# Four chained layers on one core: masking by chunk, and one-time steps moved into the turn tables

**Profile.** How to read it: one execution, slowest core, us unless ns; L and a number is a source line. 1 busy time by engine, 2 the same in 40 slices (tenths; PEclk the granted TensorE clock), 3 DMA queues, 4 the chain that set the end, 5 groups by cost and what they waited for, 6 DMA issues and landing times.

```text
span 168.9 us, 5533 instructions
## 1 busy us (share of the span) xinstructions
PE 137.8 (82%) x2180; PEld 109.3 (65%) x2180; DVE 127.6 (76%) x439; ACT 94.3 (56%) x206; POOL 75.9 (45%) x260
## 2 busy tenths in 40 slices
PE   6959995799695988999998796864959648889893
PEld 4659872687574766867987575653847336569792
DVE  0486289999996899996239466997897989999701
ACT  3599826199993362527899995462451121373160
POOL 2185006057776113002777877888851331312300
PEclk9975557699999699999999999997896995999999
DMA  6999100000000000000000000000000000000102
GB/s 158 311 400 334 36 2 0 4 2 6 4 0 4 4 0 4 2 0 0 0 4 2 4 0 4 8 0 8 4 8 0 2 4 0 0 2 4 61 1 62
DMA packets 4490, 6.11 MB, mean 36 GB/s; under 512 B 688, under 2 KB 3920, under 8 KB 4208
## 3 DMA queue, kind: packets, MB, share of 16 engines
q1 hardware_dynamic: 3728, 5.47, 9.4%
q10 hardware_dynamic: 736, 0.30, 0.7%
HBM read 5.24 MB, written 0.52 MB: 34 GB/s over the span
## 4 chain that ended last, share of the span: by engine, by line
PE 42%; DVE 29%; ACT 14%; issue 7%; DMA 5%; SPq 1%; POOL 0%; DVEq 0%; POOLq 0%
ACT kx L475 6%; DMA w1s<-in_w 5%; PE bank L960 4%; PE bank L928 4%; PE bank L995 4%; PE bank L986 4%; PE bank L971 4%; PE bank L855 3%; PE bank L930 3%; DVE xm L662 3%; DVE st L625 2%; DVE xm L666 2%; ACT kx L489 2%; PE bank L862 2%; PE bank L894 2%
## 5 line engine op out<-in xcount | busy, mean ns | idle before, releaser
L284 POOL COPY vb<-vS 32x64 f32<-32x64 f32 x192 | 47.3, 246 | 29.1 <-DVE vS L671 17.0
L363 POOL TENSOR_TENSOR rstd<-var,half 128x2 f32<-128x2 f32 x16 | 11.6, 728 | 30.1 <-DVE var L637 18.6
L475 ACT ACTIVATE kx<-bank,kbias,cst 128x160 f32<-128x160 f32 (+1 forms) x48 | 20.9, 526 | 0.0
L494 ACT ACTIVATE pr<-bank,col 128x256 f32<-128x256 f32 x32 | 13.2, 474 | 12.1 <-PE bank L995 12.1
L971 PE MATMUL bank<-cst,pr 128*128 128x128 f32 x96 | 15.9, 305 | 4.9 <-ACT pr L485 2.7
L489 ACT ACTIVATE kx<-bank 128x512 f32<-128x512 f32 x24 | 13.5, 607 | 10.3 <-PE bank L971 10.2
L465 ACT ACTIVATE qT<-bank,bqs 128x256 f32<-128x256 f32 x16 | 7.6, 476 | 17.5 <-PE bank L930 17.5
L971 PEld LDWEIGHTS bank<-cst,pr 128*128 128x128 f32 x96 | 11.7, 154 | 7.1 <-ACT pr L485 4.3
L960 PE MATMUL bank<-kx,qT 32*32 32x80 f32 (+1 forms) x768 | 12.8, 247 | 4.0 <-issue 1.7
L485 ACT ACTIVATE pr<-pr 128x320 f32<-128x320 f32 (+1 forms) x24 | 11.8, 538 | 4.8 <-DVE pr L706 4.8
L960 PEld LDWEIGHTS bank<-kx,qT 32*32 32x32 f32 x768 | 9.4, 103 | 6.8 <-issue 3.6
(11 more groups left out here) (168 smaller groups left out, 330.6 us busy)
## 6 DMA issues: line engine op xcount, KB each, us to landing
adjs<-in_adj SPq DMA_DIRECT2D x1, 1408.0 KB, 11.1
w1s<-in_w SPq DMA_DIRECT2D x1, 1152.0 KB, 7.6
w3s<-in_w SPq DMA_DIRECT2D x1, 1024.0 KB, 9.4
w2s<-in_w SPq DMA_DIRECT2D x1, 512.0 KB, 10.1
out<-xres SPq DMA_DIRECT2D x4, 128.0 KB, 1.8
xin<-in_x ACTq DMA_DIRECT2D x2, 128.0 KB, 3.1
xin<-in_x SPq DMA_DIRECT2D x2, 128.0 KB, 2.7
rowb<-in_rows SPq DMA_DIRECT2D x1, 256.0 KB, 10.5
```

What stands on the lines that cost most here:

```text
L284: return eng.tensor_copy(vb[buf(a)][c][S * r:S * r + S, :, b4, :, DH * r:DH * r + DH], src[:, :, :, DH * r:DH * r + DH])
L363: pool.tensor_tensor(rstd[c][:, :], var[c][:, :], half[:, :], ALU.pow).then_inc(rstd_done[c], 1)
L475: last = act.activation(kx[i][c][:, :, r, 0:kn], b_hi[c][:, 0:CB * kn].rearrange("p (b k) -> p b k", k=kn), ACT.Identity, bias=kbias[:, a, ...
L494: act.activation(hid[c][:, i, :], quarter[(i + 2) % 4][c], ACT.Gelu, bias=colof(name, i)).then_inc(gelu_done[c], 1)
```

**Starting point.**

| what | value |
|---|---|
| time, median of 3 runs | 171.63 us (171.18 to 172.83) |
| the profiled execution: its time, its span | 170.66 us, 168.9 us |
| busy: PE, DVE, ACT, POOL | 137.8, 127.6, 94.3, 75.9 us |
| 10 to 20 us: PE busy, DVE busy, ACT busy, granted clock | 9.55, 5.28, 10.00 us, 0.52 |
| 20 to 28 us | 6.75, 6.34, 4.00 us, 0.53 |
| 36 to 45 us | 7.66, 8.96, 8.76 us, 1.00 |
| 45 to 60 us | 12.55, 12.95, 8.43 us, 0.89 |
| 60 to 80 us | 18.29, 18.51, 10.05 us, 1.00 |
| 80 to 100 us | 18.27, 10.59, 18.62 us, 1.00 |
| clearing of one chunk on ACT (L434, L435, L436), mean | 1,039 + 504 + 399 ns |

**Task.**

```python
# layer 0: a mask of the features of each batch, drawn by weighted selection
score = mean(x over S); key = cond ** (1 / score)          # (32, 128)
sel = key >= 64th largest key of the batch
alpha = sum(score) / sum(score where sel)
x = x * ((sel & (cond < 0.9)) * alpha)[:, None, :]
# layer 1: transformer block, modulated by cond
c6 = silu(cond) @ Wc + bc                                  # shifts, scales and gates
xm = layernorm(x) * (1 + sc) + sh
x = x + g * (softmax(q(xm) @ k(xm).T per head) @ v(xm) @ Wo + bo)      # 16 heads of 8
x = x + g2 * (gelu(modulated layernorm(x) @ W1 + b1) @ W2 + b2)
# layer 2: two graph attentions over the first 20 rows, with a bias from the edge labels
self_feat = [x, cond or 0] @ W_self.T + b_self
x = x + relu(self_feat + gat(self_feat, adj) + gat(self_feat, adj.T))
# layer 3: block with one head, rmsnorm, scale and shift from cond @ film_w + film_b
x = x + softmax(Q @ K.T / sqrt(128)) @ V @ proj_w + proj_b
x = x + gelu(film(rmsnorm(x)) @ mlp_w1 + b) @ mlp_w2 + b
```

**Change tried.** The masking of a chunk becomes the first stage of each chunk on TensorE and VectorE. The products for the last layer, the film products, their evictions, the copies of selT, the clearing of the second set of buffers, and on GpSimd the bias sums and half of the flags become shared steps. The load of w1 is split in two, the film products write another bank, the clock-keeping products ahead of the mask go from 2, 2 and 2 to 3 and 7, and the 3 behind it go. Some waits are dropped or moved to the first user. All four tables are new.

```diff
-    "pe": [("turn_x0", 0), ...
+    "pe": [("mask", 0), ("turn_x0", 0), ...
-    "dve": [*_parts("stats0", 2), ("apply0", 0), ...
+    "dve": [("mask", 0), *_parts("stats0", 2), ("apply0", 0), ...
-SHARED = {"dve": [("qself", 0), *(step for c in range(NC) for step in _parts(f"edge{c}", 5))]}
+SHARED = {"pe": [("last", 0), ("films", 0)],
+          "act": [("last", 0), ("films", 0), *_parts("selT", PARTS), *_parts("zero", NC)],
+          "dve": [("qself", 0), *(step for c in range(NC) for step in _parts(f"edge{c}", 5))],
+          "pool": [("bout", 0), ("bvp", 0), *_parts("flags", NC)]}
 TURNS = {
-    "pe": "0310002111 0022112333 2201003310 2202201120 ...
-    "act": "0001112220 3310030122 1122033231 3300001111 2222001000 ...
-    "dve": "20312310s0 3s01302131 ss0s2s210s 1001220312 212s03s303 ...
-    "pool": "0312001001 2223211333 0123000001 ...
+    "pe": "0213s0s102 0011232120 3330112332 0000110031 ...
+    "act": "ssssss0010 2112233300 10013110s2 2323231s23 000011101s ...
+    "dve": "0020212013 1203310s12 12s3ss03s3 1s2s302100 3101133200 ...
+    "pool": "s02s1s3000 231s110332 132201231s ...
...
-            sp.dma_start(w1s[:, :], w1).then_inc(ld_w1, 16)
+            sp.dma_start(w1s[:, 0:W1AT["wq"]], w1[:, 0:W1AT["wq"]]).then_inc(ld_wc, 16)
             sp.dma_start(cst[:, :], consts).then_inc(ld_const, 16)
+            sp.dma_start(w1s[:, W1AT["wq"]:W1N], w1[:, W1AT["wq"]:W1N]).then_inc(ld_w1, 16)
...
-            for c in CH:
-                act.memzero(vb[1][c][:, :, :, :, 0:R * DH])
-                act.memzero(pr2[c][:, :, :, :, NONGT:])
-                last = act.memzero(p3[c][:, :, :, :])
-            last.then_inc(zeroed, 1)
...
+                elif name == "last":
+                    act.wait_ge(l3w_mm, 1)
+                    act.activation(wvp[:, :], a_lo[2][:, 0:D], ACT.Copy)
+                    act.activation(qself[:, :], a_lo[2][0:B, D:2 * D], ACT.Copy)
+                    act.activation(bvp[:, :], a_hi[2][:, 0:D], ACT.Copy).then_inc(l3w_act, 1)
+                elif name == "films":
+                    act.wait_ge(films_mm, 1)
...
+                elif name == "selT":
+                    act.wait_ge(ld_selT, 16)
+                    act.activation(selTb[B * i:B * i + B, :], selT[:, :], ACT.Copy).then_inc(selTb_done, 1)
+                elif name == "zero":
+                    act.memzero(vb[1][i][:, :, :, :, 0:R * DH])
+                    act.memzero(pr2[i][:, :, :, :, NONGT:])
+                    act.memzero(p3[i][:, :, :, :]).then_inc(zeroed, 1)
...
-            for c in CH:
-                dve.wait_ge(turned[c], turned_at["mask"])
-                dve.tensor_tensor(xres[c][:, :, :], b_lo[c].rearrange("p (t d) -> p t d", d=D),
-                                  xin[c][:, :, :], ALU.mult).then_inc(x_ready[c], 1)
...
+                if name == "mask":
+                    dve.wait_ge(turned[c], turned_at["mask"])
+                    dve.tensor_tensor(xres[c][:, :, :], b_lo[c].rearrange("p (t d) -> p t d", d=D),
+                                      xin[c][:, :, :], ALU.mult).then_inc(x_ready[c], 1)
...
-            keep_clock(a_lo[3], 2)
+            keep_clock(a_lo[3], 3)
 
             pe.wait_ge(silu_done, 1)
-            pe.wait_ge(ld_w1, 16)
+            pe.wait_ge(ld_wc, 16)
...
-            keep_clock(a_lo[3], 2)
-            pe.wait_ge(ld_w3, 16)
-            for k in range(4):
-                last = pe.matmul(a_hi[1][:, B * k:B * (k + 1)], w3of(("film1", "film2")[k // 2], k % 2),
-                                 condc[:, :], start=True, stop=True)
             last.then_inc(mods_mm, 1)
-            keep_clock(a_lo[3], 2)
+            keep_clock(a_lo[3], 7)
 
             pe.wait_ge(ld_selT, 16)
             pe.wait_ge(mask_done, 1)
-            for c in CH:
-                for t in range(T):
...
-            keep_clock(a_lo[3], 3)
             pe.wait_ge(ld_const, 16)
...
+                if name == "mask":
+                    for t in range(T):
+                        g = T * c + t
+                        last = pe.matmul(b_lo[c][:, P * t:P * t + P], selT[:, P * g:P * g + P], cmask[:, :],
+                                         start=True, stop=True)
+                    last.then_inc(turned[c], 1)
+                elif name == "last":
+                    pe.wait_ge(ld_cols, 16)
+                    pe.wait_ge(ld_w2, 16)
+                    pe.wait_ge(ld_w3, 16)
...
```

More of the change, by code:

```diff
@@ L63 @@
 STAGES = {
-    "pe": [("turn_x0", 0), *_parts("qkv0", 3), *_parts("scores0", T), *_parts("turn0", PAIRS), *_parts("values0", 2),
+    "pe": [("mask", 0), ("turn_x0", 0), *_parts("qkv0", 3), *_parts("scores0", T), *_parts("turn0", PAIRS), *_parts("values0", 2),
            ("yt0", 0), ("wo0", 0), ("res0", 0),
@@ L74 @@
             *_parts("exp2", PAIRS), *_parts("turn2", PAIRS), *_parts("qkv3", 2), ("exp3", 0), *_parts("up1", 4)],
-    "dve": [*_parts("stats0", 2), ("apply0", 0), *_parts("mod0", 2), ("v0", 0), *_parts("soft0", PAIRS + 2),
+    "dve": [("mask", 0), *_parts("stats0", 2), ("apply0", 0), *_parts("mod0", 2), ("v0", 0), *_parts("soft0", PAIRS + 2),
             *_parts("values0", 2), ("gate0", 0), ("res0", 0),
@@ L244, in build @@
          silu_done, mods_mm, mods_done, pool_chain, l3w_mm, l3w_done,
-         inverse, bqs_done, mcol_done, part_done, band_set, zeroed, selTb_done, l3w_act, spin_set, lnr_done) = (sem(n) for n in (
+         inverse, bqs_done, mcol_done, part_done, band_set, zeroed, selTb_done, l3w_act, spin_set, lnr_done,
+         films_mm, films_done, ld_wc) = (sem(n) for n in (
              "const_set", "score_mm", "score_in", "clip_set", "ln_done", "keys_done", "dve_step",
@@ L248, in build @@
              "l3w_mm", "l3w_done", "inverse", "bqs_done",
-             "mcol_done", "part_done", "band_set", "zeroed", "selTb_done", "l3w_act", "spin_set", "lnr_done"))
+             "mcol_done", "part_done", "band_set", "zeroed", "selTb_done", "l3w_act", "spin_set", "lnr_done",
+             "films_mm", "films_done", "ld_wc"))
         (turned, qkv_mm, logits, pt_mm, pv_mm, up_mm, down_mm, one_mm,
@@ L364, in inverse_root, with set_flags @@
                 pool.wait_ge(rstd_done[c], n + 1)
+            def set_flags(a, c):
+                flags = vb[a][c][:, :, :, :, R * DH:].rearrange("p t b j r -> p (t b j) r")
+                return pool.tensor_copy(flags, band[:, MEMBERS:MEMBERS + R].unsqueeze(1)
+                                        .to_broadcast([P, T * BT * J, R]))
             pool.wait_ge(bqs_done, 1)
             for c in CH:
[L368 to L371, removed]
+                last = set_flags(0, c)
             last.then_inc(const_set, 1)
[L374 to L377, removed]
+            pool.wait_ge(const_set, 1)
             def stage(name, i, c):
@@ L407, in stage @@
                     pool.wait_ge(pool_add[c], add_at["both"])
+                elif name == "bout":
+                    pool.wait_ge(ld_rows, 16)
+                    chain(pool.tensor_tensor(bout[:, :], rowb[:, 0, :], rowb[:, 1, :], ALU.add))
+                elif name == "bvp":
+                    pool.wait_ge(ld_rows, 16)
+                    pool.wait_ge(l3w_act, 1)
+                    pool.tensor_tensor(bvp[:, :], bvp[:, :], rowb[:, 2, :], ALU.add).then_inc(l3w_done, 1)
+                    pool.wait_ge(l3w_done, 1)
+                elif name == "flags":
+                    set_flags(1, i).then_inc(const_set, 1)
+                    pool.wait_ge(const_set, i + 2)
             for name, i, c in turns("pool"):
@@ L427, in _ @@
             for c in CH:
-                act.memzero(vb[0][c][:, :, :, :, 0:R * DH])
+                last = act.memzero(vb[0][c][:, :, :, :, 0:R * DH])
+            last.then_inc(zeroed, 1)
             act.wait_ge(inverse, 1)
@@ L441, in _ @@
             for k in range(6):
-                act.activation(mods[:, k, :], a_lo[1][:, B * k:B * k + B], ACT.Identity, bias=mcol[:, k:k + 1])
-            for k in range(4):
-                last = act.activation(films[:, k, :], a_hi[1][:, B * k:B * (k + 1)], ACT.Identity,
-                                      bias=mcol[:, 6 + k:7 + k],
-                                      scale=colof(("n1w", "n2w")[k // 2]) if k % 2 == 0 else 1.0)
-            last.then_inc(mods_done, 1)
[L449 to L456, removed]
+                last = act.activation(mods[:, k, :], a_lo[1][:, B * k:B * k + B], ACT.Identity,
+                                      bias=mcol[:, k:k + 1])
+            last.then_inc(mods_done, 1)
             def evac_qkv(a, part, c):
@@ L492, in gelu @@
                 name = ("b11", "b13")[m]
-                act.wait_ge(up_mm[c], MLP // 2 * m + i // 2 + 1)
+                if i % 2 == 0:
+                    act.wait_ge(up_mm[c], MLP // 2 * m + i // 2 + 1)
                 act.activation(hid[c][:, i, :], quarter[(i + 2) % 4][c], ACT.Gelu,
@@ L518, in stage @@
                         .then_inc(act_in[c], 1)
+                elif name == "last":
[5 more added lines that the diff above has]
```

(66 more changed lines are left out.)

**Outcome.** The edit saved 3.1% of the run time.

The changed kernel takes 166.96 us (165.53 to 167.34, four runs) against 172.06 us for the kernel before in the same comparison: a ratio of 0.969, interval 0.961 to 0.977. In a later comparison, beside the last of the experiments, the ratio was 0.978 (0.972 to 0.983). The kernel before scatters (medians of 172.06, 168.95 and 170.11 us in three comparisons, the last two on two different chips; one execution in the third took 383.6 us), so times are compared within one comparison where that is possible, and else as ratios to the kernel before in the same comparison.

What follows compares the result with a forecast made beforehand. The opening was taken to wait for the mask and TensorE's queue, not throughput. First query eviction at 22 + 3.2 + 2 = 27.2 instead of 33.22 gains 6, 5.5 kept: 171.6 - 5.5 = 166.1 us, range 162.0 to 169.8.

Steps and rivals of the forecast that it cites:

- the earlier start of the mask products: Opening, TensorE: mask products start at about 15.5 us instead of 18.40, with the w1 load split and other products moved.
- chunk 0 masked: Opening, VectorE: chunk 0 is masked near 16.3 us, after mask products starting at about 15.5.
- statistics near 16.7: Opening, VectorE: chunk 0's statistics start near 16.7 us instead of 22.55, six microseconds earlier.
- first projections: After chunk 0's statistics, following the new VectorE order: first projections come near 24 us instead of 31.0.
- The first query eviction: ScalarE's first eviction of a query projection: 22 + 3.2 + 2 = 27.2 us instead of 33.22, a gain of 6.
- the film evictions ahead of it: ScalarE, before its first query eviction: about 1 us of film evictions; the estimate builds on 22 us.
- The clearing: ScalarE: one chunk's clearing (1.95 us) before the first query eviction; three others (5.9 us) in slack after chunk 0's attention weights.
- The chain that carries the gain: From the first query eviction onward: the chain of waits runs over ScalarE's evictions and exponentials; 5.5 of 6 us kept.
- VectorE's saturation: VectorE, whole kernel: its work stays the same and near saturation, so 5.5 of the 6 us gain is kept.
- The other side: Whole kernel: slower by over 1%, chance 0.08; losing the whole gain and 2.5 us more gives 174 us.
- The strongest way to a slower kernel: Reordered tables: moved work, flags and clearings precede awaited steps, and an earlier chunk meets a full VectorE; 174 us.

**Why the prediction was right in its sum, and where its steps missed.**

The forecast was 166.1 us (162.0 to 169.8), a gain of 5.5 us; measured were 166.96 us and a gain of 5.1 us, and in a later comparison 0.978 of before, some 3.8 us.

**The main cause is the earlier start of the mask products, passed on as a rigid shift.** Before the change VectorE had finished the mask at 15.45 us, but TensorE was still behind the modulation products (which had waited until 10.45 us for the whole load of w1), the film products and clock-keeping products of zeros, and began the mask products at 18.40 us; after it they began at 15.32. When the changed kernel's mask alone was held back, so that these products began 3.88 us later, the time went from 165.76 to 169.86 us and the gain over the kernel before was gone (ratio 1.002 instead of 0.978). Whether the split load or the moved products freed TensorE was not separated by a run. The forecast had this step: the mask products near 15.5, chunk 0 masked near 16.3 (16.54), statistics near 16.7 (17.00), first projections near 24 (24.41).

**The first query eviction was mis-sized.** ScalarE's first eviction of a query projection was put at 27.2 us, a head start of 6; it came at 28.89, a head start of 4.3. The term that missed was the film evictions ahead of it, put to end at 22 us without a row behind that figure: the copies of selT could follow them only at 23.98. On TensorE the film products stand behind the mask products, the last-layer products and chunk 0's first turn, began at 21.30 and took 1.75 us there at a granted clock of 0.50. The clearing, put at 2 us, cost 1.7 and took back a little.

**The chain that carries the gain was named wrongly.** The forecast had ScalarE's evictions and exponentials take the head start on and VectorE's saturation cost 0.5 us. In the trace after, ScalarE is off the chain of waits (0%, 14% before), and GpSimd has 31% of it, 26% in copies of values; in a second profile of the same kernel it was 4% and 22%. The 64 copies of layer 1's values, 0.25 us each and one per 0.29 us, began at 30.79 instead of 34.57 us. Repeating 13 of them made the last copy end 2.90 us later and the last residual start 2.66 us later. Holding ScalarE for six extra copies ahead of its first query eviction moved the last residual too, by 2.22 us, with a 2.76 us hole in GpSimd's row; that the delay went by way of this hole is read from the trace, and no run shows it by itself. So the carried shift was 3.8 us at GpSimd and 3.5 in the profiled executions (170.66 to 167.13), not 5.5; the difference of medians, 5.1 us, holds scatter of the kernel before. That the forecast came so near to it is in part luck: its step to the first query eviction was 1.7 us too large and its carrier the wrong one.

**The other side did not come, but the order matters more than the forecast allowed.** The strongest way to a slower kernel was that moved work stands ahead of steps that others wait for. One chunk's moved clearing cost 1.7 us ahead of the first eviction; what the other three cost later was not singled out. But the old opening with the new order ran at 1.011 of before, the new opening with the old order at 1.008, and at 0.995 once two steps that gave the head start away (the film products and VectorE's split of qself) were moved. That last kernel took 2.35 us more than the changed one; in the profiled executions 1.18 us of that are there when GpSimd's copies begin, and the remaining microsecond or so is what the new order may be worth behind them. So all of the gain needs the head start, and with the old order only a part of it came out, as the chain of waits still ran over TensorE and ScalarE there (39% and 14%, GpSimd 2%). That clearing and flags moved into the tables help was argued only, not shown: no run moved them alone in the changed kernel.

**What to carry to other kernels.**

When several engines run in fixed orders, look for the operand that is ready and the engine that isn't: here TensorE came 2.95 us late to a finished mask, behind a wait for a whole load and products that nobody needed yet. Here a head start of 5.55 us at the first statistics had shrunk to 3.78 us at the start of the next gapless row, GpSimd's copies, and the profiled time fell by 3.5; so price a head start where such a row begins, not at the first engine that gets going. And test a new opening and a new order together as well as apart: apart, both halves measured slightly slower than before or the same.

**What was not expected of the hardware.**

TensorE's rate for the same 16 mask products had two levels. In the two profiles of the changed kernel they took 3.75 and 3.61 us (granted clock 0.50 to 0.52, the 1.2 GHz level) after an idle time of 3.33 and 3.06 us, and 2.02 us (granted clock 1.00, 2.4 GHz) in two other kernels, with VectorE's masks put first and with extra copies on GpSimd, after 2.18 and 2.06 us. With the clock falling on the way (granted 0.82 and 0.62 between 16 and 18 us) they took 2.49 us with extra copies on ScalarE and 2.94 us with the new opening ahead of the old order, after 2.97 and 3.00 us. Timeline of TensorE with VectorE's masks put first, and its mask products with extra copies on GpSimd:

```profile
9.58 3.27 PE L872 MATMUL bank<-spin 128*128 128x256 f32 x14
15.02 2.02 PE L1015 MATMUL bank<-cmask,selT 32*128 32x128 f32 x16 [2.18 <-issue]
...
15.19 2.02 PE L1028 MATMUL bank<-cmask,selT 32*128 32x128 f32 x16 [2.06 <-issue]
```

The kernel before had no idle time ahead of its mask products, and yet they took 3.78 us: TensorE was busy for all of 12 to 26 us there, at a granted clock of 0.50 throughout. The Trainium skill, "TensorE: Matmul & The Clock Gate", Part 1, states that the half rate is the default and activity releases the full one; the traces here agree only in part, as those 14 us of products did not release it.

The full clock did reach GpSimd's copies. In the kernel with extra copies on GpSimd, whose opening is the changed one, they began 14.18 us after the mask products did; in the changed kernel's two profiles and with the mask held back, all at half the clock there, 15.33 to 15.47 us after. How much of that comes out in the kernel's time was not separated.

A second surprise is in the values' way to GpSimd. In the profile after, VectorE copies chunk 0's values at 30.24 us, though TensorE had projected them by 27.62; the timeline of VectorE shows what stands in between:

```profile
27.34 0.88 DVE L571 TENSOR_TENSOR wlab<-adjs,wbb 128x704 f32<-128x704 int32 x1
28.14 0.59 DVE L663 TENSOR_SCALAR xn<-xres,mv,rstd 128x128 f32<-128x128 f32 x2
28.66 0.88 DVE L574 TENSOR_REDUCE edges<-adjs 128x64 f32<-128x704 int32 x1
29.45 0.87 DVE L577 TENSOR_REDUCE ebias<-wlab 128x64 f32<-128x704 f32 x1
30.24 0.41 DVE L690 COPY vS<-bank 128x256 f32<-128x256 f32 x1
```

Three edge steps of layer 2 (wlab, edges, ebias), of which some 2.1 us fall behind 27.62, hold up the start of GpSimd's row. Whether moving them would bring those 2.1 us was not tried.
